# Moving the block addition from VectorE to GpSimd and its constant into a TensorE product

## The edit

`add_block` leaves VectorE and runs on GpSimd as a plain sum of two tensors, between the indirect scatters: four or five scatters, then one addition, in each chunk but the first of a pass. The constant per channel is left out of X2. Its product with `row_weights` is worked out once in the setup, split in three bfloat16 pieces (`bias_rows`), and in each group of row tiles a new bfloat16 matmul with a stationary block of ones puts it into the PSUM bank ahead of the tiles' own matmuls, which now accumulate. In the second stage `add_group` adds the constant, as a three-operand instruction in place of one with two. The first slices of `scale_rows` move to other chunks of the pass.

```diff
@@ gpsimd
+            def add_block(p, j):
+                wait_apart(pool, s_q2, p.n * NCH + j + 1)
+                wait_apart(pool, s_x2s[j], p.n * 16)
+                old = next(g for g in range(NG) if last_chunk[g] >= j and (g + 1) * RGROUP * P >= (j + 1) * CW
+                           or g == NG - 1)
+                wait(pool, s_tr, (p.n - 1) * NG + old + 1)
+                pool.tensor_tensor(X2[:, j * CW:(j + 1) * CW], Z[:, p.z(j * CW)], X[:, p.x(j * CW, CW)],
+                                   ALU.add).then_inc(s_x2, 1)
...
-            def one_pass(sca):
+            def one_pass(con, rou, sca):
                 for c in range(NCH):
+                    late, j = (con, c - 1) if c else (rou, NCH - 1)
                     if sca and c:
...
                         scatter_tiles(sca, (c - 1) * TILES // (NCH - 1), c * TILES // (NCH - 1))
+                    if late:
+                        add_block(late, j)
@@ tensor
+            def bias_row():
+                pe.wait_ge(s_gw, 1)
+                mm(PRE[0:KROWS, 0:GW], col(CB).to_broadcast([P, KROWS]), row_weights[:, :],
+                   start=True, stop=True).then_inc(s_setp, 1)
...
+                            m = len(group_tiles[g])
+                            mm(ROWP[g][:, 0:m * GW], ones[0:KROWS, :], biasrow[:, 0:m, :].rearrange("p k w -> p (k w)"),
+                               start=True, stop=False)
                             for k in group_tiles[g]:
                                 at = k % RGROUP * GW
                                 last = mm(ROWP[g][:, at:at + GW], X2[:, k * P:(k + 1) * P],
-                                          row_weights[:, :], start=True, stop=True)
+                                          row_weights[:, :], start=False, stop=k == group_tiles[g][-1])
@@ vector
-            def add_block(p, j):
...
-                V.scalar_tensor_tensor(out=X2[:, j * CW:(j + 1) * CW], in0=Z[:, p.z(j * CW)], scalar=col(CB),
-                                                       in1=X[:, p.x(j * CW, CW)], op0=ALU.add, op1=ALU.add).then_inc(s_x2, 1)
+            def bias_rows():
+                def part16(t):
+                    return t[0:KROWS].rearrange("p a b -> p (a b)")[:, 0:GW]
+                high, middle = part16(onehot), part16(onenew)
+                rest, low = part16(rowsel), part16(cand)
+                dve.wait_ge(s_setp, 5)
+                step(V.memset(biasrow[:], 0.0))
+                step(V.tensor_copy(high, PRE[0:KROWS, 0:GW]))
+                step(V.tensor_tensor(rest, PRE[0:KROWS, 0:GW], high, ALU.subtract))
+                step(V.tensor_copy(middle, rest))
+                step(V.tensor_tensor(low, rest, middle, ALU.subtract))
+                for r, piece in ((0, high), (FILL_ROW, middle), (OPEN_ROW, low)):
+                    step(V.tensor_copy(biasrow[r:r + 1], piece[r:r + 1].unsqueeze(1).to_broadcast([1, RGROUP, GW])))
+                dve.sem_inc(s_br, 1)
...
-                    if rou and c >= 5:
-                        scale_rows(rou, c - 2)
+                    if rou and c == 5:
+                        scale_rows(rou, 4)
...
+                    if rou and c == 4:
+                        scale_rows(rou, 1)
...
-                        add_block(late, j)
...
-                    if rou and 2 <= c <= 4:
-                        scale_rows(rou, c - 2)
+                    if rou and c in (3, 4):
+                        scale_rows(rou, 0 if c == 3 else 2)
+                    if rou and c == 4:
+                        scale_rows(rou, 3)
...
-                V.tensor_tensor(part, image_bank(odd, g)[...], part, ALU.add).then_inc(s_c3, 1)
+                V.scalar_tensor_tensor(out=part, in0=image_bank(odd, g)[...],
+                                       scalar=col(CB), in1=part, op0=ALU.add, op1=ALU.add).then_inc(s_c3, 1)
```

More of the change, by code:

```diff
@@ L203, in metaformer_kernel @@
         cst = sb("cst", [P, 32])
+        biasrow = sb("biasrow", [KROWS, RGROUP, GW], bf16)
         RT = part_of(X, P, RING, SUB, 2 * UNIT)
@@ L268, in metaformer_kernel @@
         s_gw = sem("gate_weights_ready")
+        s_br = sem("bias_row_ready")
         s_x2 = sem("block_ready")
@@ L510, in one_pass @@
                         scatter_tiles(sca, (c - 1) * TILES // (NCH - 1), c * TILES // (NCH - 1))
+                    if late:
+                        add_block(late, j)
             def run(i, odd):
                 pick = lambda k: Pair(i + k, (odd + k) % 2) if not isinstance(i, int) or 0 <= i + k < PAIRS else None
-                one_pass(pick(-2))
+                one_pass(pick(0), pick(-1), pick(-2))
             for i in range(4):
@@ L725, in center_chunk @@
                     sign_weights()
+                if alone and c == NCH - 1:
+                    bias_row()
             def group_piece(p, q):
@@ L782, in one_pass @@
                             if g == 0 and isinstance(for_rows.n, int) and for_rows.n == 0:
-                                pe.wait_ge(s_gw, 1)
+                                pe.wait_ge(s_br, 1)
+                            m = len(group_tiles[g])
+                            mm(ROWP[g][:, 0:m * GW], ones[0:KROWS, :], biasrow[:, 0:m, :].rearrange("p k w -> p (k w)"),
+                               start=True, stop=False)
                             for k in group_tiles[g]:
@@ L1339, in one_pass @@
                             mark_full()
+                    if norm and not con and c == 2:
+                        bias_rows()
                     if rou and c >= 2:
                         route(rou, {2: 1, 3: 4, 4: 7, 5: 10, 6: 13}[c])
-                    if rou and 2 <= c <= 4:
-                        scale_rows(rou, c - 2)
+                    if rou and c in (3, 4):
+                        scale_rows(rou, 0 if c == 3 else 2)
+                    if rou and c == 4:
+                        scale_rows(rou, 3)
             software_pipeline(dve, one_pass)
@@ L1385, in add_group @@
                 part = RX[:, odd * HW:odd * HW + HW].rearrange("p (t j) -> p j t", j=PJ)[:, g * GROUP:(g + 1) * GROUP, :]
-                V.tensor_tensor(part, image_bank(odd, g)[:, 0:GROUP * PP].rearrange("p (j t) -> p j t", t=PP), part, ALU.add).then_inc(s_c3, 1)
+                V.scalar_tensor_tensor(out=part, in0=image_bank(odd, g)[:, 0:GROUP * PP].rearrange("p (j t) -> p j t", t=PP),
+                                       scalar=col(CB), in1=part, op0=ALU.add, op1=ALU.add).then_inc(s_c3, 1)
             for j in range(NCH):
```

## What the kernel has to compute

```python
def conv_block(x):                       # on the channel-normalized input
    out1 = conv3x3(sign(x + move1), sign(w3) * scale)
    out1 = rprelu(x + bn1(out1))         # y = where(y > 0, y, slope * y) + bias
    out2 = conv1x1(sign(out1 + move2), sign(w_pw) * scale)
    return rprelu(bn2(out2) + out1)
x = x + conv_block(ln_channels(x))
t = tokens(x)                            # 32 * 3136 rows of 64
h = ln_rows(t)
probs = softmax(h @ gate_w + gate_b); e = argmax(probs)
pos = rank of the row among those of its expert; kept = pos < capacity
y = (relu(h @ w1[e] + b1[e]) @ w2[e] + b2[e]) * prob * kept
out = images(t + y)
```

## Where the time went without the edit

| | |
|---|---|
| median of 3 runs | 1749.14 us |
| lowest and highest | 1744.96 and 1751.63 us |
| profiled execution | 1751.63 us, span 1749.8 us |
| busy share of the span | PE 88%, DVE 85%, ACT 70%, POOL 52% |
| mean granted TensorE clock | 0.928 of full |
| stretch 200 to 800 us (first stage) | 75 chunks, 8.0 us each |

### One profiled run, no edit

How to read it: one execution, slowest core, us unless ns; L and a number is a source line. 1 busy time by engine, 2 the same in 40 slices (tenths; PEclk the granted TensorE clock), 3 DMA queues, 4 the chain that set the end, 5 groups by cost and what they waited for, 6 DMA issues and landing times.

```text
span 1749.8 us, 39743 instructions
## 1 busy us (share of the span) xinstructions
PE 1541.2 (88%) x10198; PEld 823.2 (47%) x10198; DVE 1480.5 (85%) x3757; ACT 1230.7 (70%) x4066; POOL 905.5 (52%) x942
## 2 busy tenths in 40 slices
PE   7998988889898888788762989999999999999994
PEld 1343434334343344334431555556666666666663
DVE  3689988888888898889995778889999999999995
ACT  4888877877778687777661767776676777677661
POOL 3004436634464346544567766666565666566652
PEclk9999989889898999898875999999999999999995
DMA  9446858765567466643345577888999999999995
GB/s 252 83 112 143 182 135 191 162 162 146 123 154 181 111 105 161 153 108 97 105 121 161 157 222 225 245 233 255 295 298 316 302 322 300 314 307 286 302 307 211
DMA packets 302308, 351.96 MB, mean 201 GB/s; under 512 B 48516, under 2 KB 252516, under 8 KB 296004
## 3 DMA queue, kind: packets, MB, share of 16 engines
q1 hardware_dynamic: 260708, 264.23, 55.2%
q0 software_dynamic: 41120, 85.81, 16.1%
q10 hardware_dynamic: 320, 0.33, 0.1%
HBM read 179.70 MB, written 180.01 MB: 206 GB/s over the span
## 4 chain that ended last, share of the span: by engine, by line
DVE 39%; PE 32%; issue 12%; DMA 6%; ACT 6%; POOL 2%; SPq 2%; DVEq 1%; ACTq 0%; POOLq 0%
PE bank L852 8%; PE bank L862 7%; DVE ROWS L1386 5%; PE bank L843 4%; DMA pairs_by_group<-ROWS,idx 4%; PE bank L756 3%; DVE Z L1333 3%; PE bank L870 3%; DVE N L1377 2%; PE bank L720 2%; PE bank L812 2%; DVE N L1370 2%; DVE Z L1315 2%; DVE Z L1310 2%; DVE Z L1297 2%
## 5 line engine op out<-in xcount | busy, mean ns | idle before, releaser
L499 POOL DMA_INDIRECT pairs_by_group<-ROWS,idx x400 | 434.3, 1086 | 516.7 <-issue 370.1
L528 POOL DMA_INDIRECT results_by_pair<-X,PAIRNO x310 | 306.4, 988 | 184.8 <-issue 89.9
L1007 ACT ACTIVATE X<-bank,X 128x256 f32<-128x256 f32 x693 | 283.4, 471 | 53.6 <-PE bank L852 53.6
L852 PE MATMUL bank<-X 64*128 64x256 f32 x1848 | 263.9, 404 | 3.6 <-DVE X L1357 3.5
L862 PE MATMUL bank<-X 128*64 128x256 f32 x1848 | 250.5, 392 | 0.9 <-DVE X L1357 0.9
L756 PE MATMUL bank<-S,WB 128*128 128x448 bf16 x1008 | 229.6, 376 | 0.0
L786 PE MATMUL bank<-row_weights,X 128*128 128x144 f32 x800 | 137.2, 317 | 85.5 <-ACT SQR L987 73.3
L1000 ACT ACTIVATE X<-bank 128x256 f32<-128x256 f32 x231 | 88.5, 383 | 162.7 <-PE bank L843 161.4
L528 POOL DMA_INDIRECT results_by_pair<-S,PAIRNO x152 | 148.9, 980 | 97.7 <-PE bank L843 66.1
L852 PEld LDWEIGHTS bank<-X 64*128 64x128 f32 x1848 | 161.3, 187 | 53.9 <-issue 44.2
L843 PE MATMUL bank<-ident,X 128*64 128x128 f32 x1848 | 153.3, 287 | 25.7 <-DMA X<-pairs_by_group 19.0
(11 more groups left out here) (219 smaller groups left out, 2832.5 us busy)
## 6 DMA issues: line engine op xcount, KB each, us to landing
X<-weights_by_group SPq DMA_DIRECT2D x231, 258.5 KB
X<-pairs_by_group SPq DMA_DIRECT2D x231, 134.0 KB
pairs_by_group<-PAD SPq DMA_DIRECT2D x15, 1742.0 KB, 20.5
X<-in_x_dram SPq DMA_DIRECT2D x16, 1568.0 KB, 7.9
block_output<-X SPq DMA_DIRECT2D x112, 224.0 KB, 2.2
ROWS<-block_output SPq DMA_DIRECT2D x16, 1568.0 KB
Z<-results_by_pair SPq DMA_DIRECT2D x16, 1568.0 KB
out_dram<-ROWS SPq DMA_DIRECT2D x16, 1568.0 KB
```

The source lines that it names most:

```text
L499: pool.indirect_dma_start(rows, bass.IndirectOffsetOnAxis(ap=idx[0:m, p.odd, k:k + 1], axis=0), ROWS[0:m, p.odd, k, :], None).then_inc(s_s ...
L528: pool.indirect_dma_start(done, bass.IndirectOffsetOnAxis(ap=PAIRNO[:, u, j:j + 1], axis=0), RES[u][:, j, :], None,).then_inc(s_back[u], 16)
L852: mm(hidden(q), WR[b, ring, q // 2 * P:(q // 2 + 1) * P], XT[b, ring % 2, :], start=True, stop=True).then_inc(s_h, 1)
L1007: last = A(HB[:, ring % 2, q, :], hidden(q), ACT.Relu, bias=WR[:, ring, at:at + 1])
```

## Expected

VectorE was taken to bound most first-stage chunks: of at most 119 us for the additions, 85 us remain, and TensorE with up to 30 us of new matmuls leaves about 47 us net, giving 1702 us, range 1664 to 1742 us.

## Measured

The edit cost 0.66% of the run time.

| | before | changed |
|---|---|---|
| median of 9 runs | 1749.14 us | 1763.83 us |
| lowest and highest | 1744.87 and 1752.44 us | 1753.56 and 1766.42 us |
| ratio, 95% interval | | 1.0066 [1.0045, 1.0089] |
| profiled span | 1749.8 us | 1768.4 us |
| DVE / POOL busy, whole span | 1480.5 / 905.5 us | 1473.5 / 1051.0 us |

The kernel became 0.7% slower: 11.5 us by the ratio, 14.7 us by the medians. The profiled execution of the changed kernel, at 1770.21 us, was slower than the nine timed runs, so the 18.6 us between the two traces overstate the difference. The first stage is counted up to VectorE's first COPY_PREDICATED in the second. About 77 us of busy time of VectorE went away with the 112 additions (684 ns each), and yet VectorE is only 7 us less busy.

The account below looks back on a forecast made before the run.

Parts of the forecast that it names:

- VectorE sets the pace: First stage, 112 chunks of 8.0 us: VectorE limits most; the block addition costs 1.06 us each, at most 119 us.
- Five sevenths of it, 85 us, reach the end: First stage: a chain through GpSimd and DMA covers about two of a pair's seven chunks; the others leave 85 us.
- TensorE is the next limit: First stage, chunks relieved of the addition: TensorE limits next, and the net gain is about 47 us.
- GpSimd's addition takes about 1 us and fits between the scatters: First stage, GpSimd: four scatters and the addition make 6.6 us, just fitting a chunk of 7 to 7.5 us.
- strongest rival: First stage: later scatters, VectorE slowed through shared memory access, and new matmuls eat the gain; about 1765 us; slower 0.10.
- The way to slower: First stage: scatters land later, ScalarE waits two more times 2 us per pair; with new matmuls about 1765 us; slower 0.10.
- Nine new matmuls per pair: First stage, TensorE: 0.21 us each, about 1.9 us per pair, 30 us over 16 pairs, not all hidden.
- The added operand in the second stage: Second stage, adding the constant: costs next to nothing, since other work sets the pace there.

## Afterwards

### Why the prediction was wrong

The forecast was 1702 us, 47 us faster, with a range up to 1742 us. Measured were 1763.83 us, a ratio of 1.0066 to the kernel before. The main cause: the sum of two tensors on GpSimd (1.14 us at the median, 112 times) held VectorE's own instructions up for 56 us in all (the holds) and handed X2 to TensorE 1.26 us later in each chunk (the late handover). With GpSimd's sum cut to 56 of 448 columns the same kernel ran at 0.983 of the kernel before, with the full sum at 1.007. Two kernels with the short sum split those 2.4%. With a second sum of 336 columns behind it, into a buffer that nobody waits for, the holds came back and the ratio rose from 0.983 to 0.9955: about 1.3% (22 us) for the holds. With a memset ahead of it, which delays X2 and holds VectorE little, the ratio rose to 0.9927: about 1.0% (17 us) for the late handover. On top of this the added operand in the second stage cost 0.3%.

Point by point:

- **VectorE sets the pace, and the addition costs it 1.06 us a chunk, 119 us in all.** Right. The traces give 1.04 us over the 112 chunks, 117 us.
- **Five sevenths of it, 85 us, reach the end; TensorE is the next limit and takes the gain down to 47 us.** Right in kind, wrong in size. The kernel with the cut sum had VectorE relieved of nearly all the 117 us and almost no holds, and was 1.7% faster, 30 us; with the 0.3% that the second stage lost, the first stage gained about 36 us, less than half of the 85. Much of the rest went into waits for TensorE, and not through the new matmuls: VectorE's waits for TensorE between 200 and 800 us were 8.9 us before, 53.4 us in that kernel and 49.5 us in the changed one, and 8.1 us with the addition back on VectorE. Of the 38 us between 85 and 47 only 30 were worked out, for the matmuls. That 47 lies near 36 is luck: the new matmuls, 30 of the 38, cost next to nothing, and TensorE's own pace, which took more, had no term.
- **GpSimd's addition takes about 1 us and fits between the scatters.** The size was nearly right (1.14 us at the median; 1.26 us on the mean, as VectorE held it in turn), and GpSimd still had idle time. The Trainium skill, GPSIMD Engine Reference, "Elementwise — side-by-side cycle accounting", gives 2.6 cycles an element at 1.2 GHz, from which an estimate for 448 is 0.97 us ahead of any fixed cost; the trace has 1.14 us. The working counted four scatters to a chunk; one chunk of seven has five, and by the same figures that is 8.0 us and doesn't fit.
- **The step that failed: the sum takes nothing off for what GpSimd's addition does to the other engines.** It has no term for the holds. The prediction named slower instructions on VectorE through shared memory access within its strongest rival, but gave slower only one chance in ten and priced the holds at nothing. In the trace a 0.19 us instruction on 25 columns took 1.09 us under an addition, and the holds sum to 56 us of the 117 us saved; they cost about 22 us of time. The instructions at risk stood in the trace of before: the routing steps that follow the addition read both operands from SBUF. It has no term for the later handover either. The question asked was only whether the addition fits, but an addition that fits still delays what waits for it: Z to X2 went from 1.01 to 2.27 us, partly because in two of seven chunks GpSimd was still issuing scatters when Z was ready (there the addition starts 2.1 to 2.2 us after Z, elsewhere 0.4 to 1.0). TensorE's wait for X2 rose from 3.5 to 23.4 us between 200 and 800 us, and the delay cost about 17 us.
- **The way to slower: scatters that land later, and about 1765 us.** The scatters did not do it: ScalarE's waits for them fell from 34.3 to 22.5 us between 200 and 800 us. The 1765 us were made of two more waits of 2 us for scatters in each pair, 64 us, and the new matmuls. That the measured 1763.83 us lie next to it is luck.
- **Nine new matmuls per pair add up to 30 us on TensorE, not all hidden.** Oversized. Taken out, they changed the ratio from 1.0066 to 1.0057, 1.6 us, and the intervals leave room for 8 us at most; TensorE has waits in each pair that can take them in.
- **The added operand in the second stage costs next to nothing.** Wrong. It took 1051 ns in place of 991, 112 times, and the second stage became 8.1 us longer in the trace (778.3 to 786.4). With two operands again it was 780.6 us, and the ratio of the whole fell by 0.0032, 5.6 us. That is about half of the 11.5 us that the kernel lost by the ratio. The line lay on the chain that ended last before the change (5% of the span on the page), and the prediction did not use that.

The ledger in ratios: VectorE relieved with a short addition, three operands included, -1.7%; holds +1.3%; late handover +1.0%; sum +0.6%, measured +0.7%. Each entry is uncertain by 0.3 to 0.4%. With the addition put back on VectorE, and all else of the change kept, the ratio was 1.0046 [1.0031, 1.0061]: the move to GpSimd bought nothing that the runs show. What stays open: whether the new matmuls and the moved slices of the scaling cost anything (0.1 to 0.2%, less than the intervals), and how much of the 2.4% comes from other values in the rows or from the TensorE clock. Between 200 and 800 us that clock was granted at 0.91 in the kernel before, 0.93 in the changed one and 0.94 to 0.95 in the three kernels with the short sum; as these three have the same values and nearly the same clock, the two steps between them don't hang on either.

### What to carry to other kernels

Before work goes from VectorE to GpSimd, list which VectorE instructions will run at the same moment and how many of their inputs lie in SBUF: each with two of them that meets a GpSimd instruction with SBUF reads may be stretched by all that is left of it, as here from 0.19 to 1.09 us. Ask as well what the relieved engine will wait for next: of 117 us taken off VectorE about 36 reached the end even with the holds gone, as TensorE was close behind. An offloaded step on the way to another engine costs its longer latency as well as its time, so ask who waits for the output, not only whether the new engine has room. And look up each touched line in the chain that ended last, however small the change to it: 60 ns in a line that is 5% of that chain came out of the second stage's time nearly whole.

### What the runs showed of the hardware

- A VectorE instruction with two SBUF inputs that met GpSimd's addition took up to 1.3 us more, in one case 1.5 us, whatever its own length (0.19 to 1.09 us for 25 columns at 562.67 us), and the addition itself went from 1.13 to 2.27 us when VectorE's scaling came first. VectorE instructions with a PSUM operand were not stretched, although 50 of the Z instructions overlapped an addition by more than 50 ns.
- A GpSimd memset of 0.85 us left the most held instruction with two SBUF inputs alone (575 ns, 574 before), but the TENSOR_SCALAR on 36 columns went from 182 to 569 ns on the mean.
- 57 us of holds came with about 22 us of time, and a handover 0.9 us later in 112 chunks with about 17 us (1.3% and 1.0% against 2.4% for the full addition over the short one, each with an uncertainty of 0.3 to 0.4%).
- In VectorE, a sum of 128x448 with one PSUM input and a rearranged output took 991 ns with two operands and 1051 ns with three; from SBUF, for X2, it took 627 ns with two and 684 ns with three.
